# The product of the second layer's two weight matrices, made among the sorting products of the first stage and kept in memory until its use

**Profile.** The page is one execution under the profiler, slowest core; times in us unless marked ns, Lnnn a source line. Parts: engine busy times, 40 slices in busy tenths (PEclk is TensorE's granted clock), DMA queues, the critical chain, the costliest instruction groups (busy, mean ns, idle before and its releaser), DMA issues. The chain is left out here.

```text
span 1242.4 us, 15171 instructions
## 1 busy us (share of the span) xinstructions
PE 1148.8 (92%) x4406; PEld 603.3 (49%) x4411; DVE 834.0 (67%) x1902; ACT 555.6 (45%) x971; POOL 518.3 (42%) x444
## 2 busy tenths in 40 slices
PE   3678868999999999689999999999999999999997
PEld 1143222344444444555555555555555557445664
DVE  5984877565313141467778777787877767858887
ACT  0212323201101111357777777777777753215554
POOL 1000112323434300657666666666666400017774
PEclk9869988999999999899999999999999999999999
DMA  7997995475010021684444545444445101026664
GB/s 272 382 379 292 355 395 194 174 247 202 13 43 14 26 96 76 166 236 97 92 97 93 97 93 97 94 94 94 94 94 94 26 3 70 9 69 202 194 194 156
DMA packets 61141, 177.42 MB, mean 143 GB/s; under 512 B 12773, under 2 KB 13317, under 8 KB 53256
## 3 DMA queue, kind: packets, MB, share of 16 engines
q0 software_dynamic: 32496, 76.65, 26.2%
q1 hardware_dynamic: 28568, 99.80, 21.9%
HBM read 161.36 MB, written 15.05 MB: 142 GB/s over the span
## 5 line engine op out<-in xcount | busy, mean ns | idle before, releaser
L1303 PE MATMUL PS<-w,hidT 128*128 128x512 f32 x696 | 313.6, 593 | 0.2 <-DVE w L1215 0.2
L584 POOL DMA_INDIRECT rec_scratch<-rec_src,slot_row x84 | 97.5, 1160 | 244.8 <-DMA rec_scratch<-rec_src,slot_row 202.9
L1303 PEld LDWEIGHTS PS<-w,hidT 128*128 128x128 f32 x696 | 132.1, 190 | 133.5 <-issue 125.8
L1236 ACT ACTIVATE grow<-PS 128x512 f32<-128x512 f32 x174 | 104.0, 598 | 127.5 <-PE PS L1286 88.4
L1123 POOL DMA_INDIRECT pair_sum<-table_j,counts_rec x87 | 147.3, 1693 | 28.2 <-issue 25.9
L1115 POOL DMA_INDIRECT pair_sum<-table_i,counts_rec x87 | 87.7, 1008 | 166.3 <-PE PS L1286 93.8
L1421 POOL DMA_INDIRECT u_space<-table_j,rec x87 | 90.1, 1035 | 112.1 <-DMA table_j<-agg_rows 85.9
L1241 ACT ACTIVATE grow<-grow,two 128x512 f32<-128x512 f32 x174 | 124.8, 717 | 9.6 <-DVE grow L1173 9.5
L1173 DVE SCALAR_TENSOR_TENSOR grow<-grow 128x512 f32<-128x512 f32 x174 | 120.5, 692 | 6.0
L1246 ACT ACTIVATE grow<-grow 128x512 f32<-128x512 f32 x174 | 109.6, 630 | 5.5
L344 PE MATMUL PS<-w_rel,hT 128*128 128x512 f32 x240 | 107.1, 598 | 0.7 <-ACT stage L931 0.7
(11 more groups left out here) (241 smaller groups left out, 1796.6 us busy)
## 6 DMA issues: line engine op xcount, KB each, us to landing
ring<-basis_rows SPq DMA_DIRECT2D x56, 1024.0 KB, 7.5
ring<-basis_low SPq DMA_DIRECT2D x30, 256.0 KB, 5.8
w_scratch<-stage SPq DMA_DIRECT2D x112, 32.0 KB
rec_scratch<-ring POOLq DMA_DIRECT2D x2, 1496.0 KB, 13.4
counts_rec<-rec_scratch SPq DMA_DIRECT2D x1, 2992.0 KB, 9.5
rec_scratch<-rec_src,slot_row POOLq DMA_INDIRECT x168, 2.2
root<-L_gnn_root SPq DMA_DIRECT2D x2, 1024.0 KB, 7.1
rows_in<-in_rows_in SPq DMA_DIRECT2D x2, 1024.0 KB, 14.6
```

The lines of the kernel that those rows point to most:

```text
L584: nc.gpsimd.indirect_dma_start(out=rec3_dram, out_offset=bass.IndirectOffsetOnAxis(ap=slot_row[:, 1, t:t + 1], axis=0), in_=rec, in_offset ...
L1236: nc.scalar.activation(grow[l][:, t % 2, :], PS[:, bank, :], ACT.Exp).then_inc(sem(f"exp{l}"), 1)
L1303: m = nc.tensor.matmul(o, hidT[:, t % 2, k * P:(k + 1) * P], w2[:, k, :], start=False, stop=(k == KT - 1), skip_group_check=True)
```

**Timings so far.**

| | before |
|---|---|
| time, median of 3 | 1241.13 us |
| the profiled execution: its own time, its span | 1244.2 us, 1242.4 us |
| mean granted TensorE clock | 0.97 |
| TensorE busy (PE) | 1148.8 us, 92% |
| weight loads (PEld, beside PE) | 603.3 us, 49% |
| VectorE busy (DVE) | 834.0 us, 67% |
| ScalarE busy (ACT) | 555.6 us, 45% |
| GpSimd busy (POOL) | 518.3 us, 42% |
| memory read, written | 161.36 MB, 15.05 MB |

**Computes.**

```python
def layer2(h, src, dst):                       # a graph convolution, then a dense matrix
    ...
    norm = dinv[src] * dinv[dst]
    agg = segment_sum((h @ W_gcn)[src] * norm[:, None], dst, N) + b_gcn
    return agg @ W_dense + b_dense
def reference(x, src, dst, ...):
    x = x + layer1(relu(layernorm(x)))         # 2 relations, weights mixed from 30 bases, twice
    x = x + layer2(relu(layernorm(x)))
    x = x + layer3(relu(layernorm(x)))         # an MLP on 10,625 edges
    x = x + layer4(relu(layernorm(x)))
    return x
```

**Change tried.** The blocks of the product are made in the first stage, behind the sorts 20, 28, 36 and 42. The two matrices are loaded (1 MB each) for that behind the eighth load of a basis piece, into a buffer that is not yet in use (`counts_rec`). ScalarE evicts each block to one of the two buffers of `y_more`, and a store of 256 KB takes it to memory; the four stores are issued among the loads of the basis pieces. In layer 2 the finished product is loaded where `w_gcnT` was loaded before, and the four blocks there are gone. `w_dense` is loaded there as before.

```diff
@@ -72,6 +72,7 @@
         def dram(name, shape, dt=F32):
             return nc.dram_tensor(name, shape, dt, kind="Internal").ap()
 
+        w_both_dram = dram("w_both_scratch", (D, D))
         w1_dram = dram("w1_scratch", (8, P, D))
         w2_dram = dram("w2_scratch", (8, (KT - LOW) * P // 4, D))
         tables = [[dram(f"table_{l}_{s}", (NP, D)) for s in "ij"] for l in (2, 3)]
@@ -225,9 +226,10 @@
 
             blank = ring2[:].rearrange("p b o -> p (b o)")[:, 0:SC // 2 * REC]
             adj = ring1[:, 0:2, :].rearrange("p b o -> p (b o)")[:, 0:NT * NP].rearrange("p (c n) -> p c n", c=NT)
-            w_gcnT, w_dense = (ring2[:, 4 * j:4 * j + 4, :] for j in range(2))
+            w_both, w_dense = (ring2[:, 4 * j:4 * j + 4, :] for j in range(2))
+            gcnT_ahead, dense_ahead = (counts_rec[:, KT * D * j:KT * D * (j + 1)].rearrange("p (k o) -> p k o", k=KT) for j in range(2))
+            BOTH_LOAD, BOTH_SORT, BOTH_STORE = 7, (20, 28, 36, 42), (11, 13, 15, 17)
             all_edges = packed
-            w_both = packed[:].rearrange("p c n -> p (c n)")[:, 0:KT * D].rearrange("p (k o) -> p k o", k=KT)
             w_ij = [w_rel[0][:, r, :, :] for r in range(2)]
 
             def y(r, c):
@@ -372,6 +374,13 @@
                     if e in MIX_SORT:
                         n = MIX_FIRST + MIX_SORT.index(e)
                         mix(n, solo(piece(n)))
+                    if e in BOTH_SORT:
+                        i = BOTH_SORT.index(e)
+                        pe.wait_ge(sem("both_in"), 32)
+                        bank = solo(("both", i))
+                        for k in range(KT):
+                            m = nc.tensor.matmul(PS[:, bank, :], gcnT_ahead[:, k, i * P:(i + 1) * P], dense_ahead[:, k, :], start=(k == 0), stop=(k == KT - 1))
+                        m.then_inc(sem("side_mm"), 1)
                     if e in T0_AT:
                         c = T0_AT.index(e)
                         pe.wait_ge(sem("ident_in"), 16)
@@ -451,14 +460,8 @@
                 for k in range(KT):
                     m = nc.tensor.matmul(PS[:, bank, :], bgcn_rep[:, k, :], w_dense[:, k, :], start=(k == 0), stop=(k == KT - 1))
                 m.then_inc(sem("side_mm"), 1)
-                for i in range(KT):
-                    bank = turn(("both", i), alone)
-                    for k in range(KT):
-                        m = nc.tensor.matmul(PS[:, bank, :], w_gcnT[:, k, i * P:(i + 1) * P], w_dense[:, k, :], start=(k == 0), stop=(k == KT - 1))
-                    m.then_inc(sem("side_mm"), 1)
                 pe.wait_ge(sem("chunk_rows"), NT)
                 turn_rows(NT - 1, turn(("T2", NT - 1), alone))
-                pe.wait_ge(sem("side_ev"), side["both", KT - 1] + 1)
                 for c in range(NT):
                     pe.wait_ge(sem("side_ev"), side["T2", c] + 1)
                     product(c, w_both, turn(("YL", c), alone)).then_inc(sem("side_mm"), 1)
@@ -536,6 +539,13 @@
                                      w1_dram.rearrange("q p o -> p q o")).then_inc(sem("w_rel1_in"), 16)
                     if n % 2:
                         store(n - 5)
+                    if n == BOTH_LOAD:
+                        sp.dma_start(gcnT_ahead, a["w_gcnT"].rearrange("(k p) o -> p k o", p=P)).then_inc(sem("both_in"), 16)
+                        sp.dma_start(dense_ahead, w_of("L1_gnn_W_dense")).then_inc(sem("both_in"), 16)
+                    if n in BOTH_STORE:
+                        i = BOTH_STORE.index(n)
+                        sp.wait_ge(sem("side_ev"), side["both", i] + 1)
+                        sp.dma_start(w_both_dram[i * P:(i + 1) * P, :], y_more[:, i % 2, :]).then_inc(sem(f"both_out{i % 2}"), 16)
                     if n == 17:
                         sp.dma_start(rec3_src[:], a["edge_rec"][:, part_of(0), :]).then_inc(sem("rec3_in0"), 16)
                     if n == 13:
@@ -563,7 +573,9 @@
                     sp.dma_start(w_ij[r], a["L2_gnn_W1"][r * D:(r + 1) * D, :]
                                  .rearrange("(k p) o -> p k o", p=P)).then_inc(sem("w_ij_in"), 16)
                 sp.wait_ge(sem("summed2"), 2 * NB)
-                sp.dma_start(w_gcnT, a["w_gcnT"].rearrange("(k p) o -> p k o", p=P)).then_inc(sem("dense_in"), 16)
+                for j in range(2):
+                    sp.wait_ge(sem(f"both_out{j}"), 32)
+                sp.dma_start(w_both, w_both_dram.rearrange("(k p) o -> p k o", p=P)).then_inc(sem("dense_in"), 16)
                 sp.dma_start(w_dense, w_of("L1_gnn_W_dense")).then_inc(sem("dense_in"), 16)
                 sp.wait_ge(sem("sorted1"), 16 * ET)
                 sp.wait_ge(sem("all_edges"), 1)
@@ -747,6 +759,8 @@
                 def unpack(g, c):
 
                     v, n = packed[:, c, :], NT * g + c
+                    if n == 0:
+                        dve.wait_ge(sem("side_mm"), side["both", KT - 1] + 1)
                     w = counts[1][:, c, :] if g == 0 else ones_part[:]
                     dve.wait_ge(sem("packed"), n + 1)
                     if n > NT:
@@ -976,6 +990,11 @@
                     if e in MIX_SORT:
                         n = MIX_FIRST + MIX_SORT.index(e)
                         keep_stage(piece(n), n)
+                    if e in BOTH_SORT:
+                        i = BOTH_SORT.index(e)
+                        if i >= 2:
+                            act.wait_ge(sem(f"both_out{i % 2}"), 16)
+                        keep_product(("both", i), y_more[:, i % 2, :])
                     if e in T0_AT:
                         c = T0_AT.index(e)
                         keep_turned(("T0", c), c, True)
@@ -993,6 +1012,8 @@
                     if t in R0_COUNT:
                         c = len(R0_SORT) + R0_COUNT.index(t)
                         keep_product(("R0", c), h_rows[:, c, :])
+                for j in range(2):
+                    act.wait_ge(sem(f"both_out{j}"), 32)
                 act.wait_ge(sem("gate"), 1)
                 for n, (r, c) in enumerate(Y0):
                     keep_product(("Y0", r, c), y(r, c), gate_e[:, 2 * c + r:2 * c + r + 1])
@@ -1023,8 +1044,6 @@
                     bank = turned(("adj", n))
                     nc.scalar.copy(adj_flat[:, 512 * n:512 * n + width], PS[:, bank, 0:width]).then_inc(sem("side_ev"), 1)
                 keep_product("shift", shift_row)
-                for i in range(KT):
-                    keep_product(("both", i), w_both[:, i, :])
                 keep_turned(("T2", NT - 1), NT - 1, True)
                 act.wait_ge(sem("dinv"), 4)
                 for c in range(NT):
```

**Outcome.** About level: a run takes 0.33% more time than it did.

The kernel became a little slower: the ratio to the kernel before is 1.0033 (95% interval 1.0020 to 1.0046), with medians of 1246.96 us against 1241.73 us over 40 executions each. Forecast were 1233.5 us, 1227 to 1240, and faster.

A forecast was written before the change was run, and what follows sets the result against it. TensorE was taken as the limit in layer 2, VectorE in the sorting stage until about 65 us, then TensorE, with DMA engines full. Sum: 1241.1 - 13.6 + 6 = 1233.5 us, range 1227 to 1240.

The forecast's parts named there:

- The saving in layer 2: Layer 2, TensorE the limit: 13.90 us of product matmuls go, 0.3 us return to a bias-row eviction wait, 13.6 us saved.
- The scatter of the edge records: Layer 2: the record scatter ends some 25 us before the tables, so it leaves room for the earlier work.
- The price of the matmuls: Sorting stage: of 13.9 us of matmuls about 12 us fall into idle time; 2 us work and 1 us eviction waits remain.
- The help by the clock: Sorting stage: fuller gaps may hold the clock up; at 0.51 a block would cost 6.9 us instead of 3.5.
- a stall of 3 to 4 us: Sorting stage, first block: TensorE arrives near 37.5 us, the two matrices land near 41 us, so it waits 3 to 4 us.
- the whole growth of the stage at 6 us: Sorting stage: total lengthening from leftover matmul work, eviction waits, operand stall and clock, put at 6 us.
- strongest way to the other side: Sorting stage grows 18 us (mixes held back 8, half clock 10): kernel 1245.5 us; slower by over 0.5% given 0.05.

**Why the prediction was wrong.**

**The main cause.** The early product puts 3.1 MB of transfers (two matrices of 1 MB loaded, 1 MB of product stored) into a stage whose DMA engines were already busy 95 to 97% of the time. With these transfers left out and the matmuls kept, on data that needs no transfer, the changed kernel became 12.3 us faster by the medians (1248.9 against 1236.6 us) and 14.9 us by the ratios. Put into the kernel before by themselves, with no matmul moved, the transfers made it 13.9 us slower (ratio 1.0111, 1.0082 to 1.0139). The matmuls moved by themselves made it faster, by 8.6 us by the ratio (0.9931, 0.9905 to 0.9958) and 4.9 us by the medians. By the ratios the two parts add up to 5.2 us more, by the medians to 9.0 us; the changed kernel took 4.1 and 6.3 us more by the ratios of its two measurements, 5.2 and 7.5 us by the medians. With intervals of some 3 us to either side of each part this agrees, and closer than that it can't be told.

**The saving in layer 2 was right.** Forecast were 13.6 us, from 13.90 us of matmuls on a TensorE without pauses. From the first gathering matmul of layer 1 to the first adjacency matmul of layer 2 the traces of the changed kernel took 171.6 us, twice, against 185.8 us: 14.2 us less. The scatter of the edge records, which the forecast had given room, ended 17.4 us later than before, 10 us ahead of the first table store, and held nothing up.

**The price of the matmuls was near, as far as it can be told.** Forecast were 12 us absorbed by the waits for VectorE, 2 us left over and 1 us of waits for evictions, that is 3 us. With the matmuls alone the sorting stage grew by 3.2 us against one trace of that stage and by 5.7 us against another; the whole kernel, by the ratio, lost 5.6 us of the 14.2 us that layer 2 gives, by the medians 9.3 us. The help by the clock, which the forecast held possible, came: 1.00 instead of 0.70 from 45 to 70 us.

**The step that failed** was the one that gave the transfers a stall of 3 to 4 us ahead of the first block, and nothing else, within "the whole growth of the stage at 6 us". The stage grew by 14.7 us. The stall was 6.5 us, since the matrices landed at 44.1 us and not at 41. Behind it came what the sum had at nothing: a wait of 4.6 us for a late basis piece, and a first block that took 6.2 us instead of 3.7 at half clock. Between the traces of the changed kernel and of the one with the matmuls alone the first counting matmul, which ends the sorting stage, moved by 11.4 us; 8.2 us of it are waits for DMA (11.1 against 2.9 us) and 2.5 us that block. The size of the stall was not the whole error: with the first block put behind a later sort the stall was gone, TensorE waited 4.8 us for a basis piece at the same place, and the counting began no earlier (125.0 against 123.3 us). The forecast priced the transfers by who waits for them. Where the engines are full the bytes are paid by whichever load comes next: with the transfers alone TensorE waited 14.1 us for basis pieces in the sorting stage, where it had waited for none. The forecast held the number for this, 405 GB/s with a DMA share near 1, and used it only for the landing of the two matrices.

The forecast's own strongest way to the other side gave 1245.5 us, with 5% on slower, and 1247.0 us were measured: mixes held back (8 us), and three blocks at half clock (10 us), so that the stage grows by 18 us. Its first half happened. Of the blocks only one ran near half clock, and the growth was 14.7 us, so that the number came out that close is in part luck.

**The bytes were also dearer than their rate.** 3.1 MB at the 415 to 423 GB/s of the kernel with the transfers alone are 7.4 to 7.6 us, and the cost was 13.9 us. Its trace shows two things that may have added to it. After a wait of 8.4 us the clock stood at 0.50 from 85 to 105 us, where before it was back at 0.92 from 95 us on; the gate matmuls of layer 1 took 8.66 us instead of 7.65. (With the matmuls alone they also took 8.66 us.) And 3 MB of zeros, which GpSimd's own queue writes to memory in one burst, behind which no mix had waited before, came shortly ahead of that longest wait. No run moved this burst, so that it is a cause is not shown. In that trace 8.7 us of the growth lie before layer 1 and 2.8 us in the message layer, whose length varies by itself; what makes up the rest was not settled.

**Place, not count.** The same transfers issued some 150 to 180 us later, where the DMA engines were busy 50 to 60% of the time, cost 1.1 us (ratio 1.0015, 0.9995 to 1.0035).

**Volume or burst.** The two loads alone cost 6.8 us, the loads with the stores 13.9 us: both share the price. Whether by bytes exactly can't be told from intervals of 4 to 7 us.

**What to carry to other kernels.**

A stage can be full on two sides: count the idle time of the engine that gets the work and the idle share of the DMA engines that feed it. Where the DMA share is near 1, price each added transfer at no less than its bytes over the rate of the stage, whether or not anything waits for it (here 6.8 us for 5.0 us of bytes, and 13.9 us for 7.5), and look for a place with a low share. Don't expect much from deferring the first user of a late load there: in the one trace of it here the wait moved to the next load.

**What the runs showed of the hardware.**

Work put into the pauses of TensorE cost less than its own length: 14 us of blocks lengthened the sorting stage by 3.2 to 5.7 us. They took the place of waits for VectorE, and the clock stayed up. With the blocks alone TensorE was busy 19.87 of 25 us and the clock was 1.00; before, it was busy 16.20 us at 0.70, and its mixes took 1.94 us after a pause against 1.06 us, the two levels of 1.2 and 2.4 GHz. On the clock the Trainium skill says in "TensorE: Matmul & The Clock Gate", section "What's actually happening": "the default state is throttled, and activity releases the throttle." The traces agree. How much of the price each of the two took off was not measured.

The DMA engines went from 376 to 415 and from 373 to 423 GB/s when more was asked of them, from shares of 0.97 and 0.95 to 1.02. They were thus near the end before, but not quite at it. The Trainium skill puts the ceiling of the fabric at 435 GB/s in "DMA: Bandwidth & Descriptors", section "Where 436 GB/s comes from"; the highest stretch of 25 us here, 423 GB/s, stays under it. The same section says that for transfers from memory a lower limit of about 358 GB/s binds; this core alone moved more than that in all of these stretches.

A single profiled execution can stand far from the median: the two of the changed kernel lay 9.6 and 7.9 us below theirs, and beside the profile before (1244.2 us) either alone would have shown the change as faster.
